# Adjacency loads of six and five column blocks in place of five and four, with the edge work moved in place

## The chip, the cores and the metric

The kernel runs on one core of a Trainium2 chip. The metric is the device time of one execution in microseconds. Before the change three runs took 2580.67 us in the median (2573.98 to 2580.79).

## What is computed

A dense adjacency layer is followed by a graph-attention router over four expert networks. Cut to what matters, with N = 10000 rows of width 128:

```python
def reference(x, adj, item_feat, W_item, b_item, W_user, b_user, W_gat, ..., edge_index):
    h = item_feat @ W_item.T + b_item                    # 10000 x 128
    b = layernorm(x) @ W_user.T + b_user
    x = x + relu(adj @ h + b)                            # adj: 10000 x 10000, float32, 400 MB
    y = layernorm(x)
    g = y @ W_gat                                        # 4 heads x 4 experts
    # attention over 524288 edges and self loops, softmax per destination, sums per destination,
    # layernorm, mean over heads, the best two experts of each row, softmax of their scores
    gates = route(g, edge_index, ...)
    return x + sum(gates[:, e, None] * (gelu(y @ W1[e] + b1[e]) @ W2[e] + b2[e]) for e in range(4))
```

`jnp` clamps indices: edges whose ends lie at or above N are dropped or clamped, so the kernel first sifts the edge list.

## The kernel before

The program has a set-up, a first pass and a second pass. The change touches the first pass alone, and in it the shape of the adjacency loads and the buffers of the edge work.

**The first pass** walks 20 batches (index `i`) of 512 rows of `adj`; the last has 272. The 10000 columns are four quarters of 2496 columns and a rest of 16. A batch is cut along the columns into 18 chunks by `LOADS` (line 97): six of five blocks, then twelve of four. A block is 32 columns of each quarter, so one row of a load is a contiguous run of 640 or 512 bytes of HBM, and a chunk has 512 rows times four quarters of them. Each chunk goes through four stations:

- Two DMAs from SP (quarters 0 and 1) and two from ACT (quarters 2 and 3) bring it into one of three buffers `raw` (`load_span`, line 689 on). Load `c` is issued only once chunk `c-3` is transposed (`turned_before`). Both engines wait in their own program order.
- DVE transposes it in 32 x 32 squares into one of two buffers `turned` (L1058), then does a ration of edge work.
- PE multiplies it: two matmul instructions of 512 columns for each block (L806), summed in PSUM over the batch.
- At the end of a batch PE adds the user part (L824) and starts the next one with the rest columns (L800).

Beside this chain each batch finishes the one before it. PE turns the ReLU rows after chunk 2 (`turn_r`), the normalised rows after chunk 12 (`turn_y`, L783), and projects them after chunk 14 (`project`, L790). ACT copies the results in `turn_out` (yT, L895, between loads 15 and 16) and `rows_out` (L904, behind load 17), each with a store behind it; both wait for PE.

**The edge work** is a chain of some 360 DVE steps (`prep_steps`), of which `run_prep` issues a few after each transpose, until an estimate of their cost passes `PREP_US` (up to batch 6) or `RANK_US` (after it). What is left of it after batch 10 is issued at once. Its last rows write the slots by which POOL scatters the edges (L719).

**The histogram** takes its place in batches 11 to 19: 184 groups of 8 edges, 22 in a batch (8 in the last), spread over the chunks by `c * n // NCH`. Of each group DVE makes eight one-hots of blocks (`onehots`, L1026, two buffers), ACT eight rows of lane signs (`sides`, L924, three buffers, issued behind load `c+2`), and PE eight matmuls behind the chunk's own (L767). PE waits there for both.

Batches 0 to 2 are written out; then every engine has its own hardware loop over pairs of batches. ACT's covers batches 3 to 10, so it branches back ahead of batches 5, 7 and 9.

**The second pass** gathers, routes and runs the experts (809 us of the span). It isn't touched.

Of the kernel before, what the change touches and what calls it, by code (L numbers as in the profile page):

```python
# [12 lines left out]
P = 128  # L13
# [63 lines left out]
def adj_ffn_kernel(nc, x, adj, item_feat, W_item, b_item, W_user, b_user, W_gat, att_src, att_dst, b_gat,  # L77
# [19 lines left out]
    LOADS = [5] * 6 + [4] * 12  # L97
# [12 lines left out]
    assert NLD % NRAW == 0 and NCH % NT == 0  # L110
# [35 lines left out]
    with ExitStack() as ctx:  # L146
# [45 lines left out]
        codeB = psb("codeB", [P, VC], I32)  # L192
        blk_edge = valid[:, :].bitcast(F32)
# [7 lines left out]
        lane_edge = psb("lane_edge", [P, VC])  # L201
# [27 lines left out]
        def prep_steps(dve, v):  # L229
# [70 lines left out]
            yield from step(v.tensor_scalar(lane_edge[:, :], work, -1.0, 0.5, ALU.mult, ALU.add), VC / 2)  # L300
            yield from step(v.tensor_copy(codeB[:, :], valid[:, :]), VC / 2)
            yield from step(v.tensor_scalar(work, dst_i, LO_BITS, None, ALU.logical_shift_right), VC / 2)
            yield from step(v.scalar_tensor_tensor(out=blk_edge[:, :], in0=clamped, scalar=float(P), in1=work,
# [6 lines left out]
            fixed, holes2, shift2, marks2 = dst_i.bitcast(F32), work.bitcast(F32), live_i, clamped_i  # L310
# [4 lines left out]
            yield from compact(codeB[:, :], shift2, VC, dst_i, marks2, UC)  # L315
# [6 lines left out]
            short = codeB[:, 0:UC]  # L322
# [263 lines left out]
        with one:  # L586
# [29 lines left out]
            PREP_US = 1.1  # L616
            RANK_US = 0.9
# [142 lines left out]
            def _(pe):  # L760
# [33 lines left out]
                def body(i, par, hist=None):  # L794
# [7 lines left out]
                    for c, nb in enumerate(CHUNKS):  # L802
                        pe.wait_ge(s_turn, i * NCH + c + 1)
                        t = turned[:, c % NT, 0:GR * 32 * nb].rearrange("p (g b r) -> p g b r", g=GR, b=nb)
                        for b in range(nb):
                            mm = nc.tensor.matmul(acc[par][:, 0:cols], h_items[:, COFF[c] + b, :], t[:, 0:cols // 32, b, :],  # L806
                                                  start=False, stop=False, skip_group_check=True)
                        mm.then_inc(s_mm, 1)
                        if hist is not None:
                            histogram(*hist, c)  # L810
                        if c == 2 and not first:
                            turn_r(i)
                        if c == 5:
                            pe.wait_ge(s_u, i + 1)
                            wait(pe, s_utc, i)
                            for k in range(4):
                                mm = nc.tensor.transpose(u_ps[:, k, :], u[:, k, :], ident[:, :])
                            mm.then_inc(s_ut, 1)
                        if c == 12 and not first:
                            turn_y(i)  # L820
                        if c == 14 and not first:
                            project(i)
# [34 lines left out]
            def _(act):  # L857
# [56 lines left out]
                def sides(i, c):  # L914
# [6 lines left out]
                    for g in range(g0 + c * n // NCH, g0 + (c + 1) * n // NCH):  # L921
                        act.wait_ge(s_hist, max(g - NSIDE, -1) + 3)
                        for j in range(HG):
                            ins = nc.scalar.activation(side_lane[:, g % NSIDE, j, :], iota_lane[:, :], ACT.Sign,  # L924
                                                       bias=lane_edge[:, g * HG + j:g * HG + j + 1])
                        ins.then_inc(s_side, 1)
# [5 lines left out]
                def body(i, par):  # L932
# [22 lines left out]
                    for c in range(10, 13):  # L955
                        load(i, c)
# [38 lines left out]
            def _(dve):  # L995
# [40 lines left out]
                def body(i, par, hist=None):  # L1036
# [12 lines left out]
                    for c, nb in enumerate(CHUNKS):  # L1049
# [8 lines left out]
                        v.transpose(turned[:, c % NT, 0:n].rearrange("p (g w) -> p g w", g=groups),  # L1058
# [9 lines left out]
                        if c == 10 and not first:  # L1068
# [1113 lines left out]
```

## Time and profile before

| what | value |
|---|---|
| median of three runs | 2580.67 us |
| the profiled execution | 2570.86 us, its span 2569.0 us |
| PE, DVE busy | 2171.0 us (85%), 2172.5 us (85%) |
| ACT, POOL busy | 1060.4 us (41%), 1027.9 us (40%) |
| first pass (batch 0 to the end of batch 19) | about 97 to 1728 us of the span |
| raw loads issued, packets of all queues | 1368 whole ones (684 from SP, 684 from ACT), 872083 packets |
| granted TensorE clock, mean | 0.935 |

The shares are means over stages with different limits. The first pass has three: batches 0 to 6 and 7 to 10, with two kinds of edge work on DVE, and 11 to 19 with the histogram. A wait ends for the engine by what came last, so each stage has to be read by itself, from the time that a batch takes in it and from the waits inside.

### The profile page before, as it was taken

How to read it: one execution, taken by the hardware profiler on the slowest of the kernel's cores; microseconds unless marked ns; L12 is line 12 of the kernel's file. 1: busy time of each engine (PE TensorE's matmuls, PEld its weight loads, DVE VectorE, ACT ScalarE, POOL GpSimd, SP SyncE). 2: the span in 40 equal slices, each digit the busy share in tenths (PEclk: the TensorE clock that was granted, in tenths of full speed). 3: DMA queues.
4: the chain of work that ended last, by engine and by line, in shares of the span. 5: the costliest groups of instructions: out<-in, count | busy, mean ns of one | idle time of the engine just before them, and what ended most of it. 6: DMA issues, size and time to landing. Idle time of an engine off the chain costs nothing. (4 is left out here: it accounts for less than half of the span.)

```text
span 2569.0 us, 38192 instructions
## 1 busy us (share of the span) xinstructions
PE 2171.0 (85%) x10080; PEld 1142.7 (44%) x10080; DVE 2172.5 (85%) x4852; ACT 1060.4 (41%) x2939; POOL 1027.9 (40%) x1007
## 2 busy tenths in 40 slices
PE   3599998899898999999999999982577778787877
PEld 3233343344343444545545444461245455555555
DVE  7699999999898997888878888863688888888885
ACT  2201111111111115777777767761444444444442
POOL 5300000000000017767676776006777777666400
PEclk9799999999999999999999999995788899889888
DMA  7599999999999999999999999965121221222110
GB/s 136 154 262 267 263 265 270 242 261 287 254 287 256 267 290 266 270 242 244 254 251 254 245 232 260 229 157 104 31 47 43 60 60 35 58 58 48 41 38 16
DMA packets 872083, 469.06 MB, mean 183 GB/s; under 512 B 83233, under 2 KB 863601, under 8 KB 871362
## 3 DMA queue, kind: packets, MB, share of 16 engines
q1 hardware_dynamic: 444386, 246.59, 40.6%
q10 hardware_dynamic: 396192, 211.20, 35.1%
q0 software_dynamic: 31296, 8.92, 3.5%
q8 instruction: 77, 1.26, 0.2%
q14 instruction: 132, 1.08, 0.1%
HBM read 449.33 MB, written 17.20 MB: 182 GB/s over the span
## 5 line engine op out<-in xcount | busy, mean ns | idle before, releaser
L806 PE MATMUL acc<-turned,h_items 128*128 128x512 f32 (+1 forms) x3120 | 1395.9, 596 | 78.0 <-DVE turned L1058 76.7
L1058 DVE STREAM_TRANSPOSE turned<-raw 128x2048 f32<-128x2048 f32 (+3 forms) x360 | 875.7, 2433 | 106.9 <-DMA raw<-in_adj_dram 80.4
L806 PEld LDWEIGHTS acc<-turned,h_items 128*128 128x128 f32 x3120 | 574.4, 192 | 762.2 <-issue 567.3
L719 POOL DMA_INDIRECT edge_lists<-pay,slot x480 | 466.8, 972 | 921.3 <-DVEq L373 749.2
L1323 POOL DMA_INDIRECT gath<-node_table,source x480 | 494.4, 1030 | 183.3 <-issue 143.9
L924 ACT ACTIVATE side_lane<-iota_lane,lane_edge 128x128 bf16<-128x128 bf16 x1472 | 441.3, 387 | 133.4 <-issue 64.7
L1688 DVE CUSTOM_DVE_ANT_0 junk<-as_rows,maskT 128x384 bf16<-128x384 f32 x640 | 323.6, 553 | 74.0 <-PE as_rows L1359 69.5
L1026 DVE TENSOR_SCALAR hot_blk<-iota_tail,valid 128x80 bf16<-128x80 bf16 x1472 | 242.0, 265 | 38.7 <-PE hist_ps L767 36.9
L1359 PE MATMUL as_rows<-asT,part_sel 96*128 96x384 bf16 x640 | 192.3, 368 | 46.5 <-DVE mx L1688 44.2
L1391 PE MATMUL hid<-yTu,w_sb 128*128 128x512 f32 (+1 forms) x320 | 195.3, 696 | 18.5 <-ACT hidden L1543 16.6
L1543 ACT ACTIVATE hidden<-hid,b_sb 128x512 f32<-128x512 f32 (+1 forms) x160 | 108.1, 676 | 185.8 <-PE hid L1391 185.1
L1408 PE MATMUL experts<-w_sb,hidden 128*128 128x128 f32 x1184 | 173.2, 296 | 0.0
L1408 PEld LDWEIGHTS experts<-w_sb,hidden 128*128 128x128 f32 x1184 | 157.5, 206 | 19.6 <-issue 17.6
L767 PEld LDWEIGHTS hist_ps<-side_lane,hot_blk 128*80 128x80 bf16 x1472 | 100.7, 117 | 95.4 <-issue 90.1
L1359 PEld LDWEIGHTS as_rows<-asT,part_sel 96*128 96x128 bf16 x640 | 65.4, 108 | 145.1 <-issue 128.5
L1755 DVE SCALAR_TENSOR_TENSOR x1u<-experts,gate,x1u 128x128 f32<-128x128 f32 x296 | 103.4, 349 | 18.6 <-PE experts L1408 10.2
L767 PE MATMUL hist_ps<-side_lane,hot_blk 128*80 128x128 bf16 x1472 | 108.2, 219 | 12.7 <-ACT side_lane L924 12.7
L886 ACT ACTIVATE u<-xt,shift,rdev 128x128 f32<-128x128 f32 x80 | 33.0, 482 | 146.4 <-DVE shift L1008 146.4
L867 ACT ACTIVATE ignored<-xt 128x128 bf16<-128x128 f32 x80 | 23.6, 295 | 163.9 <-issue 94.4
L1404 PE MATMUL experts<-b_parts,onesb 3*128 3x512 bf16 x74 | 29.3, 396 | 72.5 <-DVE x1u L1755 70.8
L886 ACT ACTIVATE y<-x,shift,rdev 128x128 f32<-128x128 f32 x80 | 32.9, 481 | 124.5 <-DVE shift L1008 124.5
L1391 PEld LDWEIGHTS hid<-yTu,w_sb 128*128 128x128 f32 x320 | 62.7, 220 | 37.9 <-ACT hidden L1543 33.0
(269 smaller groups left out, 1814.9 us busy)
## 6 DMA issues: line engine op xcount, KB each, us to landing
raw<-in_adj_dram SPq DMA_DIRECT2D x456, 256.0 KB
raw<-in_adj_dram ACTq DMA_DIRECT2D x456, 256.0 KB
raw<-in_adj_dram ACTq DMA_DIRECT2D x228, 320.0 KB
raw<-in_adj_dram SPq DMA_DIRECT2D x228, 320.0 KB
lane_bc<-edge_lanes SPq DMA_DIRECT2D x20, 768.0 KB, 5.1
edge_lists<-pay,slot POOLq DMA_INDIRECT x480
gath<-node_table,source POOLq DMA_INDIRECT x480
x_rows<-x ACTq DMA_DIRECT2D x20, 256.0 KB, 4.8
```

What stands on the lines that cost most here:

```text
L719: nc.gpsimd.indirect_dma_start(lists, bass.IndirectOffsetOnAxis(ap=slot[:, j:j + 1], axis=0), pay[:, j:j + 1], None, bounds_check=NBLK * C ...
L767: mm = nc.tensor.matmul(hist_ps[:, :], hot_blk[:, idx % 2, j, :], side_lane[:, (g0 + idx) % NSIDE, j, :], start=False, stop=False, skip_gr ...
L806: mm = nc.tensor.matmul(acc[par][:, 0:cols], h_items[:, COFF[c] + b, :], t[:, 0:cols // 32, b, :], start=False, stop=False, skip_group_che ...
L924: ins = nc.scalar.activation(side_lane[:, g % NSIDE, j, :], iota_lane[:, :], ACT.Sign, bias=lane_edge[:, g * HG + j:g * HG + j + 1])
L1026: ins = v.tensor_scalar(hot_blk[:, idx % 2, j, :], iota_tail[:, :], edge, None, ALU.is_equal)
L1058: v.transpose(turned[:, c % NT, 0:n].rearrange("p (g w) -> p g w", g=groups), span[:, 0:groups, piece * nb * 32:(piece + 1) * nb * 32]).th ...
L1323: nc.gpsimd.indirect_dma_start(gath[:, i % NG, t, :], None, table, bass.IndirectOffsetOnAxis(ap=source[:, n:n + 1], axis=0), bounds_check= ...
L1359: nc.tensor.matmul(as_ps[h][:, 0:TRI * P], part_sel[:, tri, h, :], asT[:, i % 2, :], start=True, stop=True).then_inc(s_as, 1)
L1391: nc.tensor.matmul(hid_ps[:, 0:cols_of(i)], w1_sb[:, e, k * P:(k + 1) * P], yTu[:, i % 2, 0:cols_of(i)], start=True, stop=True).then_inc(s ...
L1408: mm = nc.tensor.matmul(bank_of(n)[:, e, :], hidden[:, i % NHB, e * HALVES + k, b * P:(b + 1) * P], w2_sb[:, e, k, :], start=False, stop=( ...
L1543: nc.scalar.activation(hidden[:, i % NHB, f, 0:cols_of(i)], hid_ps[:, 0:cols_of(i)], ACT.Gelu, bias=b1_sb[:, e, k:k + 1]).then_inc(s_gelu, 1)
L1688: v.tensor_tensor_reduce(out=junk[:, h, :], in0=as_ps[n % NAS][:, 0:TRI * P], in1=maskT[:, i % 2, tri * TRI:(tri + 1) * TRI, :].rearrange( ...
```

## The change

- Loads: three chunks of six blocks and twelve of five, 15 in a batch; runs of 768 and 640 bytes. `raw` and `turned` grow by a fifth.
- As 15 is odd, the buffer of `turned` goes by the number of the chunk over all batches.
- Room: `codeB` and `lane_edge` go away. The code is compacted in `valid` itself; the block numbers lie in `edge_x`, the lanes in the unused ends of `bufC`, `edge_x` and `edge_y`, which takes three steps in place of one; a copy goes away.
- `PREP_US` and `RANK_US` rise by a fifth, as the chunks do.
- PE's `turn_y` stands after chunk 11 and `project` after chunk 12; DVE's second `invert` after chunk 9. On ACT `turn_out` stands between loads 13 and 14 and `rows_out` behind load 14.

```diff
-    LOADS = [5] * 6 + [4] * 12
+    LOADS = [6] * 3 + [5] * 12
...
-        codeB = psb("codeB", [P, VC], I32)
-        blk_edge = valid[:, :].bitcast(F32)
+        blk_edge = edge_x[:, 0:VC].bitcast(F32)
+        TAIL = HC - VC
+
+        def lane_edges(e0, e1):
+
+            k, at = e0 // TAIL, VC + e0 % TAIL
+            assert (e1 - 1) // TAIL == k
+            return (bufC, edge_x, edge_y)[k][:, at:at + e1 - e0].bitcast(F32)
...
-            yield from step(v.tensor_scalar(lane_edge[:, :], work, -1.0, 0.5, ALU.mult, ALU.add), VC / 2)
-            yield from step(v.tensor_copy(codeB[:, :], valid[:, :]), VC / 2)
+            for e0 in range(0, VC, TAIL):
+                e1 = min(e0 + TAIL, VC)
+                yield from step(v.tensor_scalar(lane_edges(e0, e1), work[:, e0:e1], -1.0, 0.5, ALU.mult, ALU.add),
+                                (e1 - e0) / 2)
...
-            PREP_US = 1.1
-            RANK_US = 0.9
+            PREP_US = 1.32
+            RANK_US = 1.08
...
-                        t = turned[:, c % NT, 0:GR * 32 * nb].rearrange("p (g b r) -> p g b r", g=GR, b=nb)
+                        t = turned[:, (par * NCH + c) % NT, 0:GR * 32 * nb].rearrange("p (g b r) -> p g b r", g=GR, b=nb)
...
+                        if c == 11 and not first:
+                            turn_y(i)
                         if c == 12 and not first:
-                            turn_y(i)
-                        if c == 14 and not first:
                             project(i)
...
-                    for c in range(10, 13):
+                    for c in range(10, 12):
                         load(i, c)
...
-                    for c in range(13, 16):
+                    for c in range(12, 14):
                         load(i, c)
                     if not first:
                         turn_out(i)
-                    for c in range(16, 18):
+                    for c in range(14, NLD):
                         load(i, c)
                     if not first:
                         rows_out(i, 1 - par)
...
-                        if c == 10 and not first:
+                        if c == 9 and not first:
                             invert(1, i * 2 + 1)
```

The program's order shows two places where this moves instructions. The first is ACT in a histogram batch, from the load ahead of `turn_out` to the store behind `rows_out`. `DMA raw` with `x2` is ACT's half of a load, each eight rows of `side_lane` one group. Before, with loads 15, 16 and 17:

```order
L696 DMA raw<-in_adj_dram 32x16x128 x2
L924 ACTIVATE side_lane<-iota_lane,lane_edge 128x128 x16
L895 ACTIVATE yT<-y_ps 128x512
L897 DMA normed_columns<-yT 128x512
L696 DMA raw<-in_adj_dram 32x16x128 x2
L924 ACTIVATE side_lane<-iota_lane,lane_edge 128x128 x8
L696 DMA raw<-in_adj_dram 32x16x128 x2
L924 ACTIVATE side_lane<-iota_lane,lane_edge 128x128 x8
L904 ACTIVATE rows<-row_ps 128x96
L906 DMA node_table<-rows 128x4x24
```

With the change, loads 13 and 14:

```order
L704 DMA raw<-in_adj_dram 32x16x160 x2
L932 ACTIVATE side_lane<-iota_lane,edge_y 128x128 x8
L903 ACTIVATE yT<-y_ps 128x512
L905 DMA normed_columns<-yT 128x512
L704 DMA raw<-in_adj_dram 32x16x160 x2
L932 ACTIVATE side_lane<-iota_lane,edge_y 128x128 x16
L912 ACTIVATE rows<-row_ps 128x96
L914 DMA node_table<-rows 128x4x24
```

One load with its groups stands between the two copies in place of two, and it has two groups.

The second place is DVE at the end of batch 10, its last chunks and the edge work between them. Before (the last row stands for six transposes with nothing between them):

```order
L1058 STREAM_TRANSPOSE turned<-raw 128x2048
L370 TENSOR_SCALAR bufA<-bufA 128x480
L371 TENSOR_TENSOR bufA<-bufA,bufB 128x480
L1007 RECIPROCAL rdev<-dev 128x4
L1008 TENSOR_TENSOR shift<-minus,rdev 128x4
L1058 STREAM_TRANSPOSE turned<-raw 128x2048
L372 TENSOR_SCALAR slot<-bufA 128x480
L375 TENSOR_SCALAR nval<-nval 128x2
L376 TENSOR_SCALAR nval<-nval 128x1
L377 TENSOR_REDUCE nval<-nval 128x1
L378 TENSOR_TENSOR nval<-nval,bufA 128x1
L1058 STREAM_TRANSPOSE turned<-raw 128x2048 x6
```

With the change 18 steps stand behind the batch's last transpose. These are that transpose and the first eleven of them; seven more rows end the chain, and then comes the branch into the loop of the histogram batches:

```order
L1066 STREAM_TRANSPOSE turned<-raw 128x2560
L363 SCALAR_TENSOR_TENSOR bufA<-bufA,both 128x480
L364 COPY_PREDICATED bufB<-bufA 128x480
L365 TENSOR_SCALAR bufA<-bufB 128x480
L366 TENSOR_SCALAR bufA<-bufA 128x480
L367 TENSOR_TENSOR bufB<-bufB,bufA 128x480
L368 SCALAR_TENSOR_TENSOR bufB<-bufB,bufA 128x480
L370 TENSOR_TENSOR bufB<-bufB 128x480
L371 TENSOR_TENSOR bufB<-bufB,bufA 128x480
L373 SCALAR_TENSOR_TENSOR bufB<-bufB,bufA 128x480
L375 SCALAR_TENSOR_TENSOR bufA<-bufA,bufB 128x480
L376 SCALAR_TENSOR_TENSOR bufA<-bufA,bufB 128x480
```

The 16 closing steps from L365 on have moved: they were spread over chunks 6 to 11 of 18, with six bare transposes behind them, and now stand in one piece behind the last chunk.

## Rows read from the trace of the kernel before

**Rows 1.** The page's second part: GB/s in 40 equal slices of the span.

```profile
GB/s 136 154 262 267 263 265 270 242 261 287 254 287 256 267 290 266 270 242 244 254 251 254 245 232 260 229 157 104 31 47 43 60 60 35 58 58 48 41 38 16
```

**Rows 2.** Busy time by batch: 2, 6, 7, 8 and 14 (from one rest transpose to the next).

```profile
core 0: us, PE busy (x) PEld busy (x) DVE busy (x) ACT busy (x) POOL busy (x), PEclk, DMA share, GB/s
...
263.30:342.80 79.50, 73.57 (x180) 31.45 (x179) 79.43 (x44) 11.62 (x45) 0.00 (x0) 1.00 1.08 265
...
588.30:663.50 75.20, 73.95 (x184) 32.33 (x183) 70.54 (x102) 12.29 (x48) 0.00 (x0) 1.00 1.19 284
663.50:746.90 83.40, 75.41 (x182) 32.86 (x181) 74.72 (x62) 12.31 (x49) 0.00 (x0) 0.94 1.10 259
746.90:822.50 75.60, 73.98 (x181) 31.40 (x180) 74.23 (x61) 12.26 (x48) 0.00 (x0) 1.00 1.16 278
...
1233.70:1322.00 88.30, 86.07 (x380) 43.71 (x378) 73.03 (x202) 70.86 (x252) 62.73 (x65) 1.00 1.15 267
```

**Rows 3.** Waits of the first pass (96 to 1728 us): us in total, times, longest.

```profile
DVE turned L1058 <- DMA raw<-in_adj_dram: 80.4, 47, 7.6
...
PE hist_ps L767 <- ACT side_lane L924: 12.7, 10, 3.3
```

**Rows 4.** Timeline of DVE, from batch 7 into batch 8: start, us, instruction, idle before.

```profile
735.29 2.30 DVE L1058 STREAM_TRANSPOSE turned<-raw 128x2048 f32<-128x2048 f32 x1
737.51 0.68 DVE L353 SCALAR_TENSOR_TENSOR bufA<-bufB,iota_blk 128x480 f32<-128x480 f32 x1
738.23 1.22 DVE L355 TENSOR_TENSOR_SCAN bufA<-bufA,both 128x480 f32<-128x480 f32 x1
...
746.94 0.69 DVE L1047 STREAM_TRANSPOSE turned_rest<-raw_rest 32x512 f32<-32x512 f32 x1
748.29 2.85 DVE L1058 STREAM_TRANSPOSE turned<-raw 128x2560 f32<-128x2560 f32 x1 [0.67 <-DMA raw<-in_adj_dram]
```

**Rows 5.** Timelines of SP, PE and ACT there: `project`, and load 0 of batch 8.

```profile
737.82 1.98 SPq L696 DMA_DIRECT2D raw<-in_adj_dram  x2
...
737.16 0.97 PE L790 MATMUL row_ps<-w_rows,yT 128*128 128x24 f32 x8
...
739.32 2.93 ACTq L696 DMA_DIRECT2D raw<-in_adj_dram  x3
```

**Rows 6.** Timelines of ACT and DVE at ACT's branch ahead of batch 7.

```profile
654.20 0.42 ACTq L906 DMA_DIRECT2D node_table<-rows  x1
660.26 0.87 ACTq L696 DMA_DIRECT2D raw<-in_adj_dram  x2
...
671.01 2.85 DVE L1058 STREAM_TRANSPOSE turned<-raw 128x2560 f32<-128x2560 f32 x1 [6.78 <-DMA raw<-in_adj_dram]
```

**Rows 7.** Timelines of PE and ACT in the histogram: `turn_y` of batch 14, chunks of 15.

```profile
1297.55 0.61 PE L783 MATMUL y_ps<-ident,y 128*128 128x128 f32 x4
...
1333.37 4.51 PE L806 MATMUL acc<-turned,h_items 128*128 128x512 f32 x10
1337.72 0.61 PE L767 MATMUL hist_ps<-side_lane,hot_blk 128*80 128x128 bf16 x8
1338.17 4.51 PE L806 MATMUL acc<-turned,h_items 128*128 128x512 f32 x10
...
1300.39 1.28 ACT L924 ACTIVATE side_lane<-iota_lane,lane_edge 128x128 bf16<-128x128 bf16 x4 [1.61 <-issue]
...
1326.34 2.45 ACT L924 ACTIVATE side_lane<-iota_lane,lane_edge 128x128 bf16<-128x128 bf16 x8 [3.29 <-DVE turned L1058]
```

**Rows 8.** Timelines of DVE (first and last closing step in batch 10; batch 19) and POOL.

```profile
935.16 0.37 DVE L357 TENSOR_SCALAR bufA<-bufB 128x480 f32<-128x480 f32 x1
...
954.88 0.16 DVE L378 TENSOR_TENSOR nval<-nval,bufA 128x1 f32<-128x1 f32 x1
...
1701.59 1.38 DVE L1058 STREAM_TRANSPOSE turned<-raw 128x1152 f32<-128x1152 f32 x1 [3.59 <-DMA raw<-in_adj_dram]
...
1735.16 0.53 POOL L728 DMA_DIRECT2D edge_lanes<-bufB  x1 [132.31 <-DVE bufB L1079]
```

More of the change, by code:

```diff
@@ L109, in adj_ffn_kernel @@
     NT = 2
-    assert NLD % NRAW == 0 and NCH % NT == 0
+    assert NLD % NRAW == 0 and NT == 2
     EC = E // P
@@ L200, in adj_ffn_kernel @@
         hot_blk = psb("hot_blk", [P, 2, HG, NBLK], BF16)
-        lane_edge = psb("lane_edge", [P, VC])
         nval = psb("nval", [P, 5])
@@ L299, in prep_steps @@
             yield from step(v.tensor_scalar(work, dst_i, P - 1, None, ALU.bitwise_and), VC / 2)
-            yield from step(v.tensor_scalar(lane_edge[:, :], work, -1.0, 0.5, ALU.mult, ALU.add), VC / 2)
-            yield from step(v.tensor_copy(codeB[:, :], valid[:, :]), VC / 2)
+            for e0 in range(0, VC, TAIL):
+                e1 = min(e0 + TAIL, VC)
+                yield from step(v.tensor_scalar(lane_edges(e0, e1), work[:, e0:e1], -1.0, 0.5, ALU.mult, ALU.add),
+                                (e1 - e0) / 2)
             yield from step(v.tensor_scalar(work, dst_i, LO_BITS, None, ALU.logical_shift_right), VC / 2)
-            yield from step(v.scalar_tensor_tensor(out=blk_edge[:, :], in0=clamped, scalar=float(P), in1=work,
+            yield from step(v.scalar_tensor_tensor(out=blk_edge, in0=clamped, scalar=float(P), in1=work,
                                                    op0=ALU.mult, op1=ALU.add), VC)
@@ L307, in prep_steps @@
             v.nop().then_inc(s_z, 1)
-            fixed, holes2, shift2, marks2 = dst_i.bitcast(F32), work.bitcast(F32), live_i, clamped_i
+            fixed, holes2, shift2, marks2 = dst_i.bitcast(F32), work.bitcast(F32), live_i, work
             yield from step(v.tensor_scalar(fixed, loose, 0.0, None, ALU.is_equal), VC / 2)
@@ L314, in prep_steps @@
             yield from step(v.tensor_scalar(nval[:, 2:3], holes2[:, VC - 1:VC], -1.0, float(VC), ALU.mult, ALU.add))
-            yield from compact(codeB[:, :], shift2, VC, dst_i, marks2, UC)
+            yield from compact(valid[:, :], shift2, VC, dst_i, marks2, UC)
             c = [b[:, k * UC:(k + 1) * UC] for b in (bufA, bufB) for k in range(HC // UC)]
@@ L321, in prep_steps @@
             pair_of, share = c[6].bitcast(F32), c[7].bitcast(F32)
-            short = codeB[:, 0:UC]
+            short = valid[:, 0:UC]
             yield from step(v.tensor_scalar(pay[:, :], short, (1 << (SRC_BITS + LO_BITS)) - 1, None,
@@ L924, in sides @@
                             ins = nc.scalar.activation(side_lane[:, g % NSIDE, j, :], iota_lane[:, :], ACT.Sign,
-                                                       bias=lane_edge[:, g * HG + j:g * HG + j + 1])
+                                                       bias=lane_edges(g * HG + j, g * HG + j + 1))
                         ins.then_inc(s_side, 1)
@@ L1057, in body @@
                         span = raw[:, ld % NRAW, 0:GR * 32 * LOADS[ld]].rearrange("p (g w) -> p g w", g=GR)
-                        v.transpose(turned[:, c % NT, 0:n].rearrange("p (g w) -> p g w", g=groups),
+                        v.transpose(turned[:, (par * NCH + c) % NT, 0:n].rearrange("p (g w) -> p g w", g=groups),
                                     span[:, 0:groups, piece * nb * 32:(piece + 1) * nb * 32]).then_inc(s_turn, 1)
```

## The prediction

> **What bounds the kernel now.** I read the slices of the page first, then the busy times batch by batch, then the waits, and then timelines at the places where the program's order changes.
>
> The slices show 240 to 290 GB/s through the whole first pass, and a fifth of that behind it [rows 1]. That looks like a pass paced by its transfers, but the rate isn't a ceiling: batch 2 moves 265 GB/s and batch 6, with the same loads, 284 [rows 2]. So the batches have to be told apart. In batch 2 DVE is busy for 79.43 of 79.50 us: the edge work behind each transpose makes DVE the bound, as in all of batches 0 to 5. In batch 6, with little edge work, PE is busy for 73.95 of 75.20 us. Batch 8 has both close together, DVE 74.23 and PE 73.98 of 75.60 us. Batch 7 does the same work as batch 8 and takes 83.40 us; neither engine is busier, so some 7.8 us are a stall. In batch 14 the histogram makes PE the bound, with 86.07 of 88.30 us. I take 74.0 us as what PE needs for a batch without histogram.
>
> In the whole pass DVE waited 80.4 us for raw data, 7.6 us at the longest [rows 3]. The long ones stand at ACT's loop branch: ahead of batch 7 ACT issues its half of load 0 only at 660.26, 6 us behind the store that closes its loop body, and DVE starts at 671.01 after 6.78 us of waiting [rows 6]. Batches 5, 7 and 9 have this.
>
> **The change, part by part.** Times are against the profiled execution, 2570.9 us (span 2569.0); that lies 9.8 us under the median of the three runs.
>
> *Longer runs.* The bytes stay, and of 10000 x 4 x 18 = 720,000 runs 120,000 go away. If a run's cost were all fixed, the transfers would take 17% less time; if all in its bytes, the same time. This pays only where DVE waits for raw data and PE in turn runs dry. In batch 6 I take 1.0 us (75.2 towards 74.0). In batch 19 a wait lasts 3.59 us [rows 8]; its chunks are short, and I take 3.0 us there. The first load is a fifth larger: at 265 GB/s, 1.3 MB take 4.9 us, so batch 0 starts 1.0 us later. The Trainium skill (DMA: Bandwidth & Descriptors, "Why small descriptors are slow (HBM only)") speaks of about three cycles of fixed cost for a packet beside 32 bytes in each cycle. By that page 18 runs of a quarter row cost 366 cycles and 15 cost 357, an estimate of 2.5%, near the lower end of my bounds. The trace of before can't show this, as its rate changes from 265 to 284 GB/s between batches with equal runs.
>
> *DVE's steps.* A transpose of five blocks takes 2.85 us, one of four 2.30 [rows 4], so 0.55 for a block and 0.1 fixed. Three fewer a batch are 0.3 us, over the six batches that DVE bounds 2.0 us. A copy goes and two short steps come: nothing. The edge work up to batch 6 keeps its sum and is only moved ahead: nothing. In batches 7 to 9 both budgets give two steps behind each chunk, now 30 in place of 36. Three steps take 0.68, 1.22 and about 0.7 us [rows 4], so DVE loses 5.2 us a batch and PE becomes the bound there: 75.6 to 74.0, three times, 4.8 us.
>
> *The lump.* What these batches no longer do comes in one piece behind batch 10. The 16 closing steps stood between 935.16 and 955.04 [rows 8]; less five transposes of 2.3 us and under a microsecond of other rows that is 7.9 us. Then come the rest transpose (0.7) and a six-block one (3.4): 12 us in which PE has the last chunk (4.4 us), perhaps a part of the one before and the user part (1 us). PE stands for 4 to 8 us; I take 6.0. POOL's slots come some 20 us later too, but POOL waited 132.31 us near the pass's end [rows 8], which covers that.
>
> *ACT between the two copies.* In a histogram batch ACT starts the side rows 2.84 us after PE's `turn_y` starts (1297.55 to 1300.39), and a group takes 2.45 us [rows 7]. Before, the groups of chunk 13 stood ahead of `turn_out`, and PE wanted the next ones only two chunks after `turn_y`. Now the two groups of chunk 12 stand behind `turn_out` of chunk 11. They are ready at 5.3 and 7.7 us after `turn_y` starts. PE is back at its chunk after 0.6 us, needs 4.35 us for five blocks (1333.37 to 1337.72) and 0.45 for a group: it wants them at 5.0 and 5.4. It waits 2.3 us in each of batches 11 to 18: 18.6 us. Today PE waits 12.7 us for side rows in the whole pass [rows 3]. Nothing hides this, as PE is the bound there. Low end: 0, should PE be held at that chunk by something else anyway.
>
> *ACT's half of load 0.* `rows_out` waits for `project`, and the next batch's loads stand behind it on ACT's queue. Before, `project` came after chunk 14 of 18 and load 0 was allowed by the transpose of chunk 15: SP issued it at 737.82, ACT at 739.32, 2.2 us after `project` at 737.16 [rows 5]. Now `project` comes after chunk 12 of 15 and load 0 is allowed by the transpose of that same chunk, after which PE still multiplies it for 4.4 us. So ACT is 6.5 us behind SP in place of 1.5. Load 0 of batch 8 had landed by 748.29, after DVE had waited 0.67 us for it [rows 4]: no slack. Against the 5.0 us stand two chunks that are 0.55 us longer each. If landing takes the same 9.0 us from ACT's issue plus a fifth for the bytes, DVE is 5.7 us late; if the emptier queue brings it in 5 us, not at all. ACT's half of load 14 is issued about 5 us ahead and no longer in the way, so I stay near the lower end: 1.0 us at the starts of batches 2, 3, 4, 6, 8 and 10, 6.0 in all. At the three branches ACT is late by 6 us anyway, and longer chunks stand against a later `project`: nothing, with 4 us each way for ends.
>
> Sum: 1.0 - 1.0 - 3.0 - 2.0 - 4.8 + 6.0 + 18.6 + 6.0 = +20.8 us. That is 2591.7 us against the profiled execution, and 2601.5 against the median.
>
> **The rivals.**
>
> *The transfers set the pace after all (faster).* For it speaks that DVE and PE are so close that a late chunk reaches PE, and that the longest stalls end with raw data. Against it: in batch 2 DVE hardly waits at all. If half of the 80.4 us of waits went, the result would be 20.8 + 4.0 - 40.2 = -15.4, or 2565.3 us. The page named above leads there too: an estimate of 2.5% on a pass of 1631 us is 41 us.
>
> *ACT's waits fall together with others (the same).* If PE is held at chunk 12 by DVE's one-hots at the same time, and the late half of load 0 lands in time, 18.6 and 6.0 go: -3.8 us, 2576.9. For it speaks that PE's waits for the side rows are short now; against it, that PE in batch 14 leaves only 2.2 us of idle time.
>
> *The late half of load 0 decides (slower still).* With 5.7 us at six starts and 4 at each branch, 40 us come on top: 2641.7. It decides from the point where landing takes over 6 us from ACT's issue. Ahead of batch 7 it took 10.8 us [rows 6], with SP's next two loads beside it; now only one stands there.
>
> That the runs aren't longer in fact can be left out: the built order shows loads of 160 and 192 elements.
>
> **How the numbers follow.** I give the forecast 0.54, the first rival 0.20, the second 0.17, the third 0.09. A difference under 0.3% (7.7 us) can't be told from no change; this puts the borders at 2573 and 2588. The forecast's own range is 2589 to 2620 (lump 4 to 8, load 0 between 0 and 20). Faster 0.20, same 0.17, slower 0.63. The range of 2565 to 2628 leaves out half of the first rival and most of the third.
>
> **What would show it.** Right: PE's wait for side rows up from 12.7 to about 30 us, at the second of two groups of chunk 12; ACT's load 0 about 6 us behind SP's; a PE gap of some 6 us ahead of batch 11; batches 8 and 10 near 74 us; batches 1 to 4 as long as before. Wrong: batches 1 to 4 shorter by several microseconds each, or histogram batches that keep their 86 us.

## The result and the profile after

The changed kernel takes 2647.69 us in the median of four runs (2644.75 to 2651.45), the kernel before beside it 2578.32 us (2573.98 to 2580.79): a ratio of 1.0286 (95% interval 1.0269 to 1.0303), 69.4 us slower. The prediction had the sign, at 2601.5 us, but not the size: the time lies 20 us above its range.

The packets fall from 872083 to 748044, by 124,039; 120,000 of them are the runs that went. The waits of the kernel after, to be held against [rows 3] (engine, line, releaser: us in total, times, longest):

```profile
DVE turned L1066 <- DMA raw<-in_adj_dram: 143.7, 54, 8.1
...
PE acc L814 <- DVE turned L1066: 108.0, 78, 6.7
...
PE hist_ps L775 <- ACT side_lane L932: 18.1, 14, 3.7
```

DVE waits 63.3 us more for raw data. PE's wait for side rows, which the prediction made the dearest term, is up by 5.4 us only in total (18.1 against 12.7); where it stands has changed, and the account of the prediction comes back to it. The busy times of batches 2, 6, 7, 8 and 14, in the columns of [rows 2]:

```profile
266.60:352.00 85.40, 75.37 (x180) 32.09 (x179) 84.16 (x43) 11.75 (x45) 0.00 (x0) 0.98 1.04 250
601.30:681.60 80.30, 72.98 (x178) 31.24 (x176) 72.31 (x105) 11.52 (x44) 0.00 (x0) 0.99 1.13 255
681.60:765.80 84.20, 77.28 (x184) 34.32 (x185) 70.42 (x55) 12.70 (x51) 0.00 (x0) 0.95 1.15 266
765.80:848.20 82.40, 75.02 (x181) 33.31 (x180) 69.67 (x52) 11.95 (x47) 0.00 (x0) 0.96 1.12 256
1291.60:1388.50 96.90, 92.68 (x382) 46.87 (x380) 73.16 (x198) 70.00 (x250) 70.87 (x73) 0.94 1.13 237
```

Batch 8 is the plainest. DVE has 4.56 us less to do than before (5.2 were predicted), yet the batch takes 82.40 us in place of 75.60, and neither DVE (69.67) nor PE (75.02) fills it. So a stall has come. Where it stands is seen in the timelines at the batch's end (start, us, engine, line; in brackets the idle time before, and what ended it):

```profile
824.32 0.93 SPq L704 DMA_DIRECT2D raw<-in_adj_dram  x2
...
828.72 0.60 PE L791 MATMUL y_ps<-ident,y 128*128 128x128 f32 x4
...
829.44 0.60 ACT L903 ACTIVATE yT<-y_ps 128x512 f32<-128x512 f32 x1 [10.54 <-PE y_ps L791]
830.20 0.42 ACTq L905 DMA_DIRECT2D normed_columns<-yT  x1
830.93 0.94 ACTq L704 DMA_DIRECT2D raw<-in_adj_dram  x2
...
832.90 2.85 DVE L1066 STREAM_TRANSPOSE turned<-raw 128x2560 f32<-128x2560 f32 x1 [1.14 <-DMA raw<-in_adj_dram]
...
843.68 2.85 DVE L1066 STREAM_TRANSPOSE turned<-raw 128x2560 f32<-128x2560 f32 x1 [6.60 <-DMA raw<-in_adj_dram]
...
846.58 3.78 PE L814 MATMUL acc<-turned,h_items 128*128 128x512 f32 x4 [6.22 <-DVE turned L1066]
```

The transpose of chunk 11 ends at 824.1 and lets load 14 go. SP issues its half at 824.32. ACT stands in `turn_out`, waiting for PE's `turn_y` behind chunk 11, and issues its half at 830.93, 6.6 us later. The last part lands just before 843.68, where DVE has waited 6.60 us for it, and PE then waits 6.22. The same gap of 5 to 8 us stands ahead of the last chunk in batches 3 to 8 and 10 to 16. In the kernel before it was otherwise. These are the transpose that lets the last load of batch 8 go, both halves of that load, and its own transpose:

```profile
806.86 2.31 DVE L1058 STREAM_TRANSPOSE turned<-raw 128x2048 f32<-128x2048 f32 x1
...
809.39 0.94 ACTq L696 DMA_DIRECT2D raw<-in_adj_dram  x2
...
809.40 0.85 SPq L696 DMA_DIRECT2D raw<-in_adj_dram  x2
...
818.50 2.30 DVE L1058 STREAM_TRANSPOSE turned<-raw 128x2048 f32<-128x2048 f32 x1
```

Both halves went 0.2 us after they were allowed, and the load's last part landed at 817.80, 8.6 us after; DVE came to it at 9.3. That is all the slack there was.

In the histogram the late chunk looks different on PE. Batch 14 of the kernel after, PE's timeline around the late chunk, and DVE's transpose of that chunk:

```profile
1363.38 4.46 PE L814 MATMUL acc<-turned,h_items 128*128 128x512 f32 x10
1368.39 0.61 PE L775 MATMUL hist_ps<-side_lane,hot_blk 128*80 128x128 bf16 x8 [0.55 <-ACT side_lane L932]
1370.72 1.04 PE L775 MATMUL hist_ps<-side_lane,hot_blk 128*80 128x128 bf16 x8 [1.72 <-ACT side_lane L932]
1371.56 1.85 PE L798 MATMUL row_ps<-w_rows,yT 128*128 128x24 f32 x8
1373.23 6.63 PE L814 MATMUL acc<-turned,h_items 128*128 128x512 f32 x10
...
1380.19 4.56 PE L814 MATMUL acc<-turned,h_items 128*128 128x512 f32 x10
...
1377.29 2.85 DVE L1066 STREAM_TRANSPOSE turned<-raw 128x2560 f32<-128x2560 f32 x1 [6.56 <-DMA raw<-in_adj_dram]
```

After idle times of 0.55 and 1.72 us, both for side rows, the same ten matmuls take 6.63 us in place of 4.46. Rows of 1.04 and 1.85 us for what takes 0.61 and 0.97 elsewhere show the granted clock at its lower level, 1.2 in place of 2.4 GHz. Over the batch its mean is 0.94 where it was 1.00, and PE is busy for 92.68 us in place of 86.07 [rows 2] with the same work. At this place that isn't a second price: the transpose of the last chunk ends at 1380.14, and PE takes the chunk up at 1380.19, so at the higher clock it would have waited for it instead. Most of the 8.6 us by which the batch is longer go back to that late chunk: with load 14's half alone put right (below) it takes 90.8 us in place of 96.9, and with the side rows alone put right 95.3.

### The profile page after: what moved, and what is told of

It reads as the page before. It is cut to its first block and busy times, and to the rows that moved or that the text cites. A ratio compares the mean times of both kernels' runs of the same rounds, so it can differ in the third digit from the quotient of the medians.

```text
span 2646.8 us, 37341 instructions
## 1 busy us (share of the span) xinstructions
PE 2202.3 (83%) x10080; PEld 1162.0 (44%) x10080; DVE 2171.5 (82%) x4793; ACT 1059.8 (40%) x2939; POOL 1027.3 (39%) x1007
## 2 busy tenths in 40 slices
DMA packets 748044, 468.97 MB, mean 177 GB/s; under 512 B 79201, under 2 KB 739569, under 8 KB 747330
## 5 line engine op out<-in xcount | busy, mean ns | idle before, releaser
L814 PE MATMUL acc<-turned,h_items 128*128 128x512 f32 (+1 forms) x3120 | 1415.8, 606 | 108.2 <-DVE turned L1066 108.0
L1066 DVE STREAM_TRANSPOSE turned<-raw 128x2560 f32<-128x2560 f32 (+3 forms) x300 | 865.1, 2884 | 170.9 <-DMA raw<-in_adj_dram 143.7
L814 PEld LDWEIGHTS acc<-turned,h_items 128*128 128x128 f32 x3120 | 593.0, 197 | 815.8 <-issue 626.8
L1034 DVE TENSOR_SCALAR hot_blk<-iota_tail,edge_x 128x80 bf16<-128x80 bf16 x1472 | 241.2, 261 | 53.4 <-PE hist_ps L775 46.1
L932 ACT ACTIVATE side_lane<-iota_lane,bufC 128x128 bf16<-128x128 bf16 x576 | 172.3, 387 | 61.2 <-issue 17.3
L932 ACT ACTIVATE side_lane<-iota_lane,edge_x 128x128 bf16<-128x128 bf16 x576 | 172.2, 387 | 43.6 <-issue 19.1
L775 PE MATMUL hist_ps<-side_lane,hot_blk 128*80 128x128 bf16 x1472 | 106.0, 221 | 23.5 <-ACT side_lane L932 18.1
L1763 DVE SCALAR_TENSOR_TENSOR x1u<-experts,gate,x1u 128x128 f32<-128x128 f32 x296 | 103.5, 350 | 18.6 <-PE experts L1416 10.7
L932 ACT ACTIVATE side_lane<-iota_lane,edge_y 128x128 bf16<-128x128 bf16 x320 | 95.9, 388 | 30.6 <-issue 24.3
```

The lines of the kernel that those rows point to most:

```text
L775: mm = nc.tensor.matmul(hist_ps[:, :], hot_blk[:, idx % 2, j, :], side_lane[:, (g0 + idx) % NSIDE, j, :], start=False, stop=False, skip_gr ...
L1034: ins = v.tensor_scalar(hot_blk[:, idx % 2, j, :], iota_tail[:, :], edge, None, ALU.is_equal)
L1066: v.transpose(turned[:, (par * NCH + c) % NT, 0:n].rearrange("p (g w) -> p g w", g=groups), span[:, 0:groups, piece * nb * 32:(piece + 1) ...
L1763: ins = v.scalar_tensor_tensor(out=x1u[:, i % NX, b, :], in0=bank_of(i * UB + b)[:, e, :], scalar=gate[:, i % PAIR * UB + b, e:e + 1], in1 ...
```

## The experiments

All are compared with the kernel before, on the same chip in the same job.

### Load 14 and the side rows, one at a time

**Load 14's DMA ahead of `turn_out`** (its side rows stay behind):

```diff
+                    load_span(act, i, 14, (2, 3))
                     if not first:
                         turn_out(i)
-                    for c in range(14, NLD):
-                        load(i, c)
+                    sides(i, 14 - SIDE_LAG)
```

> ScalarE's half of load 14 is issued ahead of turn_out in place of behind it; the side rows of chunk 12 and everything else stay where the change put them. Theory (late half of load 14): the changed kernel is 69 us slower because this half is issued 6 to 7 us after SyncE's in nearly every batch from 3 on, and VectorE waits that long for the last chunk (idle on raw data 143.7 us against 80.4 before). Then its idle time on raw data falls by 50 to 70 us to about 75 to 95, the gap ahead of the last chunk falls below 1 us, and the time falls by 40 to 65 us to 2585 to 2610. Rival 1 (side rows of chunk 12 behind turn_out hold TensorE in the last nine batches): they stay behind, so the time stays within 5 us of 2647.7. Rival 2 (the longer transfers themselves land later): the gap ahead of the last chunk moves to another chunk and the time stays above 2630.

Measured: 2618.87 us, ratio 1.0168 (1.0151 to 1.0185), 28.8 us less than the change. The gaps ahead of chunk 14 are gone, but the gain falls short of the expected 40 to 65 us. DVE's wait for raw data is still long:

```profile
DVE turned L1066 <- DMA raw<-in_adj_dram: 97.9, 40, 12.2
```

The timelines of SP, ACT and DVE at load 0 of batch 9 say where:

```profile
831.16 1.59 SPq L704 DMA_DIRECT2D raw<-in_adj_dram  x1
...
836.80 0.42 ACTq L914 DMA_DIRECT2D node_table<-rows  x1
843.91 8.10 ACTq L704 DMA_DIRECT2D raw<-in_adj_dram  x6
...
854.02 3.38 DVE L1066 STREAM_TRANSPOSE turned<-raw 128x3072 f32<-128x3072 f32 x1 [11.84 <-DMA raw<-in_adj_dram]
```

DVE now waits for chunk 0: 11.84 us here, 12.25 ahead of batch 7, 4 to 6.4 in batches 6, 8 and 10, where the changed kernel had 0.7 to 4.3. Load 0's half is late as well; while load 14's held DVE back, it was hidden. Ahead of batch 9 two delays add up: 5.6 us from SP's issue to the store of `rows_out`, and 7.1 us more to ACT's first load behind its branch.

**The side rows ahead of `turn_out`** (the DMA stays behind):

```diff
+                    sides(i, 14 - SIDE_LAG)
                     if not first:
                         turn_out(i)
-                    for c in range(14, NLD):
-                        load(i, c)
+                    load_span(act, i, 14, (2, 3))
```

> The side rows of chunk 12 are written ahead of turn_out, ScalarE's half of load 14 stays behind it, and so somewhat later than in the changed kernel wherever ScalarE is still writing rows when TensorE's transposes are done. Theory (late half of load 14): no gain; the time stays within 8 us of 2647.7, and idle time of TensorE on side rows falls by 5 us or less. Rival 1 (the side rows): the prediction's 2.3 us a batch over eight batches come back, 18 us, to about 2629.

Measured: 2648.72 us, ratio 1.0283 (1.0266 to 1.0300), no change. PE's wait for side rows fell from 18.1 to 8.6 us, and no time came of it, as load 14 holds the same stretch. The side rows are not the cause.

**Both ahead of it**, with the whole step `load(i, 14)` moved:

```diff
+                    load(i, 14)
                     if not first:
                         turn_out(i)
-                    for c in range(14, NLD):
-                        load(i, c)
```

> Load 14 and its side rows both stand ahead of turn_out, as one step. Theory: as with load 14 alone, 2585 to 2610; and if the side rows cost what the trace shows as TensorE's wait on them over that of the kernel before (18.1 against 12.7 us), 5 us less than load 14 alone. Rival 1: 18 us less than load 14 alone.

Measured: 2621.25 us, ratio 1.0174 (1.0157 to 1.0191), as with load 14 alone. This too was expected lower. PE's waits for side rows fell little here, from 21.3 us with load 14 alone to 17.0, as others came at other chunks; so this pair doesn't show what the rows would cost with load 14 on time.

### Load 0 as well

```diff
-                    for c in range(0, 3):
+                    load(i, 0)
+                    if not isinstance(i, int) or i > 1:
+                        rows_out(i - 1, par)
+                    for c in range(1, 3):
                         load(i, c)
...
-                    if not first:
-                        rows_out(i, 1 - par)
```

> As the kernel with load 14 and its side rows ahead of turn_out, and besides rows_out of a batch stands behind load 0 of the next batch in place of ahead of it, so that ScalarE's half of load 0 no longer waits for TensorE's projection. Theory (every half that ScalarE issues late delays VectorE): the 0.6 to 4.3 us ahead of chunk 0 go too where VectorE has no slack, 10 to 40 us less than the kernel with load 14 alone, to 2550 to 2590. Rival (VectorE's slack at the batch's start takes load 0's delay in): within 5 us of it.

Measured: 2576.45 us, ratio 1.0006 (0.9994 to 1.0018): 44.8 us less than the kernel with both ahead, 71.2 less than the change, and level with the kernel before. DVE's wait for raw data is down to what it was:

```profile
DVE turned L1067 <- DMA raw<-in_adj_dram: 78.2, 46, 9.8
```

DVE's timeline at the starts of batches 7 and 8:

```profile
675.11 3.38 DVE L1067 STREAM_TRANSPOSE turned<-raw 128x3072 f32<-128x3072 f32 x1 [9.81 <-DMA raw<-in_adj_dram]
...
751.18 3.38 DVE L1067 STREAM_TRANSPOSE turned<-raw 128x3072 f32<-128x3072 f32 x1 [1.11 <-DMA raw<-in_adj_dram]
```

Batch 8 starts with a wait of 1.11 us; batch 7, behind ACT's branch, still with 9.81. So putting the two late halves right gives back as much as the whole loss: 29 us for load 14, and 42 more for load 0 once load 14 is on time. Not all of it is owed to the change: the same order of ACT gives the old 18 loads 8.3 us as well (below). Load 0 alone put right was not tried; in that order the shares may be others.

### The places alone, with the old loads

The kernel before, its 18 loads and its edge work untouched. Only the places move, to where the change has them as counted from the end of the loads:

```diff
-                        if c == 12 and not first:
-                            turn_y(i)
                         if c == 14 and not first:
+                            turn_y(i)
+                        if c == 15 and not first:
                             project(i)
...
-                    for c in range(13, 16):
+                    for c in range(13, 17):
                         load(i, c)
                     if not first:
                         turn_out(i)
-                    for c in range(16, 18):
+                    for c in range(17, 18):
                         load(i, c)
```

> The kernel before with 18 loads, and only the places moved to where the changed kernel has them as counted from the end of a batch's loads: turn_y behind chunk 14 (the chunk whose transpose lets load 17 go), project behind chunk 15 (which lets the next load 0 go), turn_out between loads 16 and 17. Theory (the 69 us of the change are its late halves of the last load and of load 0, not its longer loads): slower by 50 to 75 us, 2628 to 2653, VectorE's idle time on raw data rises from 80 to 130 to 150 us, the gap ahead of chunk 17 to 5 to 7 us. Rival (the loads of 320 and 384 KB make the lateness matter, since they land later): slower by 20 us or less.

Measured: 2648.06 us, ratio 1.0281 (1.0260 to 1.0302): the change's own loss, without its loads. DVE's wait for raw data is that of the change, too:

```profile
DVE turned L1058 <- DMA raw<-in_adj_dram: 147.3, 56, 9.2
```

The timelines of SP, ACT and DVE at load 17 of batch 14:

```profile
1345.31 0.85 SPq L696 DMA_DIRECT2D raw<-in_adj_dram  x2
...
1349.90 0.60 ACT L895 ACTIVATE yT<-y_ps 128x512 f32<-128x512 f32 x1 [4.67 <-PE y_ps L783]
1350.52 0.37 ACTq L897 DMA_DIRECT2D normed_columns<-yT  x1
1350.94 1.15 ACTq L696 DMA_DIRECT2D raw<-in_adj_dram  x2
...
1360.58 2.31 DVE L1058 STREAM_TRANSPOSE turned<-raw 128x2048 f32<-128x2048 f32 x1 [7.05 <-DMA raw<-in_adj_dram]
```

It is the picture of load 14 again: SP at 1345.31, ACT 5.6 us later, DVE 7.05 us short. From batch 2 on the gap ahead of chunk 17 is 2.7 to 9.2 us in every batch. Larger loads aren't needed for it. PE's wait for side rows rises to 30.6 us in this run, so by itself it doesn't part the late load from the side rows; the run with the side rows alone put right does that, for the 15 loads.

### What the longer loads are worth

**The 18 loads with ACT's order of the kernel that lost nothing** (its `project` goes to chunk 15, so that it doesn't wait for the later `turn_out`):

```diff
+                    load(i, 0)
+                    if not isinstance(i, int) or i > 1:
+                        rows_out(i - 1, par)
...
-                    for c in range(13, 16):
+                    for c in range(13, 18):
                         load(i, c)
                     if not first:
                         turn_out(i)
-                    for c in range(16, 18):
-                        load(i, c)
-                    if not first:
-                        rows_out(i, 1 - par)
```

> The kernel before with its 18 loads, its runs of 640 and 512 bytes and its edge work as they were, and ScalarE's order as in e4_rows_later: all 18 loads, then turn_out, and rows_out behind load 0 of the next batch; TensorE's project goes from chunk 14 to chunk 15, as turn_out now stands behind load 17. It tells what the 15 longer loads are worth once ScalarE is late for none. Theory 1 (the longer runs are worth little; all that e4_rows_later won back was lateness, and the kernel before had 1.5 to 2.8 us of lateness a batch as well): 2555 to 2575, that is under e4_rows_later by up to 20 us. Theory 2 (the longer runs are worth some 10 to 20 us, and e4_rows_later pays them with the 8.7 us of ranking steps behind batch 10): 2570 to 2585, level with the kernel before and with e4_rows_later.

Measured: 2567.57 us, ratio 0.9962 (0.9949 to 0.9975): 8.3 us less than before, and 8.9 less than the 15 loads in that order. It lies in the range of the first theory and under that of the second.

**The lump spread.** The 15 loads in that order, with a third step behind each chunk of batch 10:

```diff
-                        going[0] = run_prep(prep_chain, RANK_US if i > BASE_AFTER else PREP_US)
+                        going[0] = run_prep(prep_chain, 1.25 if i == 10 else RANK_US if i > BASE_AFTER else PREP_US)
```

> As e4_rows_later, with a ration of 1.25 us in batch 10, so that three ranking steps follow a chunk there and not two, and the lump of 18 steps (8.7 us) that ran behind batch 10 is spread over its chunks. Theory: VectorE has 2.85 us of transposing and 1.9 of steps for a chunk that TensorE takes 4.6 to 5 us over, so a third step fits for the most part: 3 to 7 us less, 2569 to 2573. Rival: VectorE becomes the later one in batch 10 and the steps cost there what they cost behind it: within 2 us of 2576.5.

Measured: 2576.72 us, ratio 0.9999 (0.9986 to 1.0012), no gain. PE's timeline at the start of batch 11, in the kernel with the lump and in this one:

```profile
989.29 2.04 PE L808 MATMUL acc<-turned_rest,h_rest 16*128 16x512 f32 x2 [5.51 <-DVE turned_rest L1056]
992.46 8.41 PE L814 MATMUL acc<-turned,h_items 128*128 128x512 f32 x12 [1.13 <-DVE turned L1067]
```

```profile
987.91 1.02 PE L832 MATMUL acc<-uT,w_userT 128*128 128x512 f32 x2
988.77 0.22 PE L854 MATMUL hist_ps<-side_lane,hot_blk 128*80 128x128 bf16 x1
988.92 1.12 PE L808 MATMUL acc<-turned_rest,h_rest 16*128 16x512 f32 x2
989.97 5.42 PE L814 MATMUL acc<-turned,h_items 128*128 128x512 f32 x12
```

The idle 5.51 us have gone, and PE comes to batch 11 no more than 0.4 us earlier: up to that point the steps cost as much as the lump did. Behind it the lump had a further price, as the first twelve matmuls took 8.41 us where they now take 5.42, and PE starts batch 12 at 1072.25 in place of 1076.19. By batch 18 this lead is gone (1588.37 and 1588.75); in between DVE waits 22.0 us for raw data in place of 15.6. Why it does is not settled.

**ACT's loop over batches 3 to 10 written out**, first with 15 loads:

```diff
-                with act.Fori(0, (HIST_FROM - 3) // 2) as k:
-                    body(k * 2 + 3, 1)
-                    body(k * 2 + 4, 0)
+                for i in range(3, HIST_FROM):
+                    body(i, i % 2)
```

> As e4_rows_later, with ScalarE's loop over batches 3 to 10 written out, so that no branch of its own lies ahead of load 0 of batches 5, 7 and 9, where VectorE still waits 8.9, 9.8 and 8.5 us for chunk 0. Theory (ScalarE's branch back makes its half of load 0 late there): those gaps fall to about 1 us and the time falls by 15 to 25 us, to 2552 to 2562, below both kernels. Rival (the gap comes from another engine's branch, SyncE's or TensorE's): within 4 us of e4_rows_later.

Measured: 2555.28 us, ratio 0.9920 (0.9906 to 0.9934), below both kernels. The gaps at the starts of batches 5, 7 and 9 fall from 8.9, 9.8 and 8.5 us to 2.3, 2.5 and 2.1.

Then with 18 loads, by the same edit:

> The kernel before with 18 loads, ScalarE's order of e6_18_loads_act_order and ScalarE's loop over batches 3 to 10 written out, so e8_act_unrolled without the 15 longer loads and without the edge work in place. It tells what these are worth once neither turn_out, rows_out nor ScalarE's branch delays a half. Theory 1 (the longer runs are worth nothing here, as the loads land ahead of their turn with either length): 2545 to 2560, at or under e8_act_unrolled's 2555.3, since e6_18_loads_act_order was 9 us under e4_rows_later. Theory 2 (the longer runs are worth 10 us or more, and were hidden by ScalarE's branch ahead of batches 5, 7 and 9): 2565 or more.

Measured: 2565.18 us, ratio 0.9954 (0.9937 to 0.9971). The first theory is out: the branch gave back 21 us with 15 loads and 2.4 with 18. The order of the two has turned round, and now the 15 loads are 9.9 us ahead.

**DVE's loop over batches 11 to 18 written out too** (15 loads):

```diff
-                with dve.Fori(0, (NB - 1 - HIST_FROM) // 2) as k:
-                    body(k * 2 + HIST_FROM, 1, (k * (2 * HIST_N), HIST_N))
-                    body(k * 2 + HIST_FROM + 1, 0, (k * (2 * HIST_N) + HIST_N, HIST_N))
+                for i in range(HIST_FROM, NB - 1):
+                    body(i, i % 2, ((i - HIST_FROM) * HIST_N, HIST_N))
```

> As e8_act_unrolled, with VectorE's loop over batches 11 to 18 written out as well: every second batch there takes 88 to 90 us between VectorE's turns of the rest and the others 82 to 83, and the changed kernel's VectorE row ahead of such a turn shows 6.04 us with no releaser. Theory (the branch back on VectorE costs about 5 us at each of four turns): 10 to 20 us less, 2535 to 2545. Rival (TensorE sets the pace there and takes it in): within 4 us of 2555.3.

Measured: 2529.55 us, ratio 0.9820 (0.9803 to 0.9838), 25.7 us less, more than expected. In the traces the branch stands at three turns, ahead of batches 13, 15 and 17, so this is 8.6 us for each.

**All loops of the first pass written out**, SyncE's and TensorE's in the same way:

```diff
-                with eng.Fori(0, (NB - 4) // 2) as k:
-                    body(k * 2 + 3, 1)
-                    body(k * 2 + 4, 0)
-                body(NB - 1, 1)
+                for i in range(3, NB):
+                    body(i, i % 2)
```

> As e10_dve_unrolled, with the loops of SyncE and TensorE written out too. Theory (what is left ahead of chunk 0 and 1 in batches 12, 14, 16 and 18, 1 to 2 us each, is SyncE's branch): 3 to 8 us under e10_dve_unrolled. Rival: the longer programs cost fetches of their own, within 3 us of it or slower.

Measured: 2521.71 us, ratio 0.9789 (0.9773 to 0.9804): 54 us under the kernel before, the best version found. Two histogram batches of it:

```profile
1139.00:1220.80 81.80, 81.80 (x357) 41.86 (x356) 72.72 (x199) 64.72 (x225) 62.28 (x65) 1.00 1.13 262
1220.80:1302.60 81.80, 81.80 (x357) 41.86 (x356) 73.14 (x204) 64.39 (x224) 57.43 (x60) 1.00 1.11 262
```

PE is busy for the whole batch at a clock of 1.00. A faster transfer could win nothing there.

**And the same with 18 loads:**

> e11_all_unrolled with the kernel before's 18 loads and edge work: ScalarE's order as in e6_18_loads_act_order, and the loops of all four engines written out. It tells what the 15 longer loads and the edge work in place are worth, taken together, when no order and no branch delays a half load. Theory 1 (they are worth about 10 us there, as between e9_18_loads_unrolled and e8_act_unrolled): 2528 to 2540. Theory 2 (nothing, or they cost, as between e6_18_loads_act_order and e4_rows_later, where 18 loads were 9 us faster): 2510 to 2524.

Measured: 2526.09 us, ratio 0.9801 (0.9783 to 0.9820), between the two theories. DVE's waits for raw data are 53.8 us, those with 15 loads 48.5. Two histogram batches, and PE's longest wait in the first of them:

```profile
1132.60:1215.30 82.70, 81.80 (x357) 41.63 (x355) 71.47 (x197) 63.82 (x223) 63.07 (x65) 1.00 1.11 256
1215.30:1298.60 83.30, 82.37 (x357) 41.95 (x358) 72.30 (x201) 64.80 (x226) 58.26 (x60) 1.00 1.13 259
...
1169.81 0.61 PE L765 MATMUL hist_ps<-side_lane,hot_blk 128*80 128x128 bf16 x8 [0.60 <-ACT side_lane L920]
```

The same batches take 0.9 and 1.5 us longer, and 0.6 us of this is the wait for side rows in each, which has nothing to do with transfers. Over the pass the two kernels differ in both directions (us from rest transpose to rest transpose, one execution of each):

| batches | 18 loads | 15 loads | difference |
|---|---|---|---|
| 0 to 5 | 486.5 | 483.8 | -2.8 |
| 6 | 72.2 | 76.4 | +4.2 |
| 7 to 9 | 227.8 | 223.1 | -4.7 |
| 10 and 11 (the lump) | 156.0 | 165.6 | +9.6 |
| 12 to 17 | 497.4 | 490.7 | -6.7 |
| 18 | 89.6 | 81.7 | -7.9 |

Batch 18 counts for little: a single wait for raw data of 5.3 us stands in it with 18 loads, and in other runs one of 7.7 or 8.1 us with 15. The 4.4 us between the two medians are inside the intervals. So longer loads and the edge work in place were worth -8.9, +9.9 and +4.4 us in three pairs that are otherwise alike, but for the place of `turn_y`, which stays behind chunk 12 with 18 loads: a few microseconds, and their sign hangs on what else is late.

## Why the prediction was right or wrong

**The step that failed** is the sentence "ACT's half of load 14 is issued about 5 us ahead and no longer in the way". Ahead of load 0's half it was, by 5.25 us at batch 8 (750.25 and 755.50), but it was late itself, and the sum has no term for that. The rule that I worked out for load 0 (the transpose that lets a load go is that of the chunk whose PE work ACT waits for, so ACT is late by PE's time for the chunk) holds for load 14 word for word, with `turn_out` and chunk 11 in place of `rows_out` and chunk 12. I didn't go through it a second time. Measured, the half is 6.6 us late, a gap of 5 to 8 us in 13 batches; moving that DMA alone gave 28.8 us back. That the sign came out right is luck in good part: 18.6 of the 20.8 us forecast were side rows, which took no time that was measured.

**Load 0 (+6.0)** had the right mechanism and the wrong size. ACT was to be 6.5 us behind SP and is 6.4 (755.50 against 749.11, at batch 8). But the last part landed 11.5 us after ACT's issue, at 767.02, not 9.0 us, and the third rival's condition, landing over 6 us from the issue, held. "At the three branches ACT is late by 6 us anyway: nothing" was wrong: `rows_out` and the branch add up, and at batch 9 ACT came 13.5 us after the transpose that lets load 0 go (829.91 to 843.43). Together this is 42 us where I had 6, some 8 of which the kernel before could have had as well, and it shows only once load 14 is on time. The rival with 2641.7 us was thus nearest, though it put all of it on load 0.

**The side rows (+18.6)** had the right mechanism and no price. Behind `turn_out`, where no such wait stood before, PE waits 13.0 us for the rows of chunk 12 in batches 11 to 18: 2.27 us in batch 14 (the 0.55 and 1.72 above; 2.3 said), 0.6 to 2.3 in the others. The 6.4 us of wait that the kernel before had at another chunk of batches 11 to 17 are gone, so the total rises by 5.4 only. But "nothing hides this" was wrong: halving the wait bought nothing. The case named for the low end, that PE is held there by something else anyway, came true, by the late load and not by the one-hots that the second rival had in mind. What these rows would cost with load 14 on time is not shown.

**The lump (+6.0)** stands as a gap: 4.33 us of idle PE ahead of batch 11 in the changed kernel, 5.51 in the kernel with both late halves put right. As a price it was rather too small: in the pair of the table batches 10 and 11 take 9.6 us longer. Spreading it was tried, and no time came of it.

**DVE's steps (-2.0 and -4.8)** can be read from the same table, the pair in which all loops are written out: 2.8 us less in batches 0 to 5, 4.7 less in 7 to 9. Both terms are about the size predicted, and were buried under the stall.

**The longer runs.** Batch 0 starts 0.8 us later (1.0 said). Batch 6 (-1.0) gained nothing, at 80.30 us, because of its chunk 14, and with nothing late it still takes 76.4 us against 72.2. Batch 19 (-3.0) gained nothing either: PE needs 52.6 us from its start of that batch to the last matmul, against 52.3, and the wait there lasts 4.5 us in place of 3.6. The first rival, that the transfers set the pace and 41 us could be won, is out: the old loads with the new places cost the same 69 to 72 us, and with nothing late the two kinds lie 4.4 us apart. No run here shows the estimate of 2.5% from the Trainium skill (DMA: Bandwidth & Descriptors, "Why small descriptors are slow (HBM only)") in the time; where nothing is late, PE is the bound.

**What would have shown it** was half useful. ACT's load 0 is 6 us behind SP's, as said. The gap ahead of batch 11 came. PE's wait for side rows was to rise to 30 us and rose to 18.1. Batch 8 was to fall to 74 us, which it does (73.8) once both late halves are put right; batch 10 was to do so too, and takes 82.5 us even there.

## What to carry to other kernels

An engine that computes and also issues half of a transfer delays that transfer by whatever it waits for: for each load write down the event that lets it go and the event that the engine's queue stands at, and do so for every load, the last of a batch and the first of the next above all. When the number of chunks changes, the order must be judged by these distances and not by the place in the list. Before a transfer is made more efficient, take the stalls out: here moving copies behind loads and writing out loops gave 50 us with the old loads (2575.64 to 2526.09), and the longer runs no more than a few on top.

## What the runs showed of the hardware

A branch back was dear. In the changed kernel DVE's turn ahead of batch 15 shows 6.04 us with no releaser, and PE's start then waits:

```profile
1388.56 0.70 DVE L1055 STREAM_TRANSPOSE turned_rest<-raw_rest 32x512 f32<-32x512 f32 x1 [6.04 <-issue]
...
1389.40 1.09 PE L808 MATMUL acc<-turned_rest,h_rest 16*128 16x512 f32 x2 [2.85 <-DVE turned_rest L1055]
```

The waits with no releaser are 17.5 us there, and 16.1 in the kernel in which only ACT's loop is written out. With DVE's loop written out too they go, and 25.7 us with them. DVE has 73 us of work in these batches of 82, so by its busy share the branch should have been covered. It wasn't: PE runs dry behind it, and the granted clock falls. Two batches of the kernel in which only ACT's loop is written out, the first without DVE's branch in it and the second with it:

```profile
1148.00:1230.30 82.30, 82.30 (x358) 42.06 (x357) 72.13 (x194) 64.17 (x224) 62.68 (x65) 1.00 1.13 253
1230.30:1320.70 90.40, 84.37 (x354) 42.53 (x353) 75.22 (x206) 65.26 (x228) 63.23 (x65) 0.96 1.12 245
```

The batch with the branch is 8.1 us longer, more than the branch's 5.30 us of waiting.

That the 15 loads gained 21 us from ACT's loop and the 18 loads 2.4 is settled in part. Batches 5, 7 and 9 fall by 23.0 us with 15 loads and by 9.5 with 18, where the gaps ahead of their chunk 0 had been shorter (1.1, 6.8 and 5.6 us against 8.9, 9.8 and 8.5). But with 18 loads batch 10 then takes 78.8 us in place of 71.9, with 13.3 us of waits for raw data in place of 7.6, and why is open. Open, too, is why a late half needs 11.5 us to land where both halves together had landed 8.6 us after they were allowed. In batch 8 the last of the 64 parts of load 14 lands 5.2 us after the 62nd (843.59 and 838.43), but in the other batches from 3 to 10 this is 0.3 to 2.9 us, so it doesn't explain the gaps there.
